# Gated mix: the output product moved from the middle to the end of TensorE's step, behind the gates

## The chip, the cores and the metric

The kernel runs on one core of one Trainium2 chip. The metric is the device time of one launch in microseconds (us), the median of several runs. The core has five engines that run side by side, each working off its own queue in order: TensorE (PE in the profile; PEld is its weight load), VectorE (DVE), ScalarE (ACT), GpSimd (POOL) and SyncE (SP, which issues DMAs here). They wait for one another through semaphores only.

## The reference, cut to what matters

The whole program is four transformer layers, each an attention and a feed-forward part, on 4096 tokens of 128 channels. The change lies in the first attention. Its last part mixes four branches (two FIR filters, the delta rule's result and the values) with gates that a small network computes from the input and from four statistics of each branch, per token and head:

```python
local_short = _fir(v_direct, fir_short_w)
local_long = _fir(v_direct, fir_long_w)
stats_vec = jnp.concatenate([_stats(local_short), _stats(local_long), _stats(delta_out), _stats(v_direct)], -1)
hs_exp = jnp.broadcast_to(hidden_states[:, :, None, :], (B, L, NH, HID))
gate_in = jnp.concatenate([hs_exp, stats_vec], -1)
h1 = jax.nn.gelu(gate_in @ mlp_w1 + mlp_b1, approximate=False)
logits = h1 @ mlp_w2 + mlp_b2
probs = jax.nn.softmax(logits / jnp.exp(log_temp), -1)
probs = FLOOR + (1.0 - 4.0 * FLOOR) * probs
o = probs[..., 0:1] * local_short + probs[..., 1:2] * local_long + probs[..., 2:3] * delta_out + probs[..., 3:4] * v_direct
o = o * jax.lax.rsqrt(jnp.mean(o * o, -1, keepdims=True) + EPS) * o_norm_w
return o.reshape(B, L, NH * DV) @ Wo
```

`_stats` gives mean, variance, mean of the absolute values and L2 norm over the 32 channels of a head.

## The kernel before, in words

The program runs its stages one after the other, with the activations kept on the core as xT (128 channels by 4096 tokens). `l0_attn` calls six functions in turn; the last is `gated_mix` (L574). It cuts the 4096 tokens into 8 blocks of 512 and takes them through a software pipeline of 11 steps, `at` = 0 to 10 (L621, L651). In step `at`, block `at` gets its statistics, block `at` - 1 its hidden layer and gates, block `at` - 2 its softmax and mix, and block `at` - 3 its norm, its output product and the addition to xT. Below, "step 4" is the step with `at` = 4. Steps 3 to 7 have all four parts; steps 1 and 2 have gates and no output product, step 8 has both and no statistics, steps 9 and 10 have no gates.

The order of the work is written out by hand, one loop over the steps for each engine. Nothing is planned by a program: an engine waits at its next instruction until the semaphores named there are reached, and everything behind it in its queue waits too. What each does in a full step, in the order of its queue:

- **TensorE** (L651 to L661): the hidden products of heads 0 and 1 of block `at` - 1 (L633, 128 by 128 weights w1a on the normalized input; L636, 32 rows of w1b on the turned statistics stF, which head 0 waits for). Then `output` (L647 to L649): it waits for o_ready, which ScalarE's norm_out sets, and multiplies wo by oF into psy. Then the four gates (L644, 128 by 32 weights w2 on h1), where gate h waits for the Gelu of head h, and behind gates 0 and 1 the hidden products of heads 2 and 3. Every product is f32 and shows as two instructions.
- **ScalarE** (L715 to L733): square_out (L668), the logits (L673), the absolute values (L678), root (L684), exponent (L688), squares (L693, L697), norm_out (L702), four Gelus (L709), norms (L713). Changes of function put table loads in between.
- **VectorE** (L835 to L855): means (L761, L763), mean_square (L768), absolutes (L772), normed (L776 to L782), logits (L786 to L790), variances (L796 to L799), weights (L803 to L810), weigh (L814 to L817), add_half (L823), finish (L832 and L833: it waits for y_ready, which the output product sets, and adds psy to xT), turn_stats (L826 to L829: it waits for norm_ready, which ScalarE's norms set, and turns the statistics into stF).
- **GpSimd** (L751 to L755): center (L741) and its half of the mix (L747, L749). SyncE loads the weights ahead of the loop and does nothing in it.

There is one h1 buffer for every second head, one ps_h bank likewise, and one oF; norm_out waits until the output product of the block before has read oF (L701).

Of the kernel before, what the change touches and what calls it, by code (L numbers as in the profile page):

```python
# [39 lines left out]
def at_least(engine, sem, n):  # L40

    if n > 0:
        engine.wait_ge(sem, n)
# [14 lines left out]
def cols(x, b, n=1):  # L58

    return x[:, bass.ds(b * SEQ, n * SEQ)]  # L60
# [73 lines left out]
def l0_attn(nc, xT, xnT, c, t):  # L134
# [10 lines left out]
    with ExitStack() as outer:  # L145
        ph = Phase(nc, outer, "l0a")
        k, v = ph.sb("k", [P, TOK]), ph.sb("v", [P, TOK])
        heads, tri = ph.sb("heads", [P, L0_H]), ph.sb("tri", [P, 3, L0_C])
        loaded = ph.sem("loaded")
        with nc.Block() as block:  # L150
            @block.sync
            def _(sp):
                sp.dma_start(heads[:], t["heads4"]).then_inc(loaded, 16)
                sp.dma_start(tri[:], t["tri32"]).then_inc(loaded, 16)
                sp.wait_ge(loaded, 16 * 2)
        clear(nc, ph.sems)
        with ExitStack() as inner:
            ph = Phase(nc, inner, "l0d")
            q, att, tt = (ph.sb(n, [P, TOK]) for n in ("q", "att", "tt"))
            beta = ph.sb("beta", [P, NSEQ * L0_N])  # L160
            delta_inputs(nc, xnT, t, q, k, v, att, tt, beta, heads, tri)
            short, long = ph.sb("short", [P, TOK]), ph.sb("long", [P, TOK])
            delta_inverse(nc, tt, t, v, short, long)
            delta_chunks(nc, q, k, v, att, tt, beta, heads, tri)
            delta_scan(nc, q, k, att, tt, heads)
            gated_mix(nc, xT, xnT, t, (short, long, k, v))
# [407 lines left out]
def gated_mix(nc, xT, xnT, t, branches):  # L574
# [4 lines left out]
    with ExitStack() as ctx:  # L579
# [20 lines left out]
        with nc.Block() as block:  # L600
            @block.sync
            def _(sp):
                loads = ((w1a, "w1a"), (w1b, "w1b"), (w2, "w2p"), (wo, "Wo"), (b1, "b1"), (b2, "b2p"), (temp, "temp"), (onorm, "onorm"))
                for dst, name in loads:
                    sp.dma_start(dst[:], t[f"L0_attn_{name}"]).then_inc(loaded, 16)
                sp.wait_ge(loaded, 16 * len(loads))
# [13 lines left out]
        live = lambda b: 0 <= b < NSEQ  # L620
# [7 lines left out]
        @block.tensor  # L628
        def _(pe):
            def hidden(b, h):  # L630
                n = b * H + h
                at_least(pe, h1_ready, n - 1)
                pe.matmul(ps_h[:, n % 2, :], w1a[:], cols(xnT, b), start=True, stop=False)  # L633
                if h == 0:
                    pe.wait_ge(st_ready, b + 1)
                pe.matmul(ps_h[:, n % 2, :], w1b[h * C:(h + 1) * C, :], stF[h * C:(h + 1) * C, b % 2, :], start=False, stop=True,  # L636
                          tile_position=(h * C, 0)).then_inc(h_ready, 1)

            def gate(b, h):
                n = b * H + h  # L640
                pe.wait_ge(h1_ready, n + 1)
                if h == 0:
                    at_least(pe, lg_ready, b - 1)
                pe.matmul(ps_l[h * C:(h + 1) * C, b % 2, :], w2[:], h1[:, n % 2, :], start=True, stop=True).then_inc(l_done, 1)  # L644

            def output(b):
                pe.wait_ge(o_ready, b + 1)  # L647
                at_least(pe, y_taken, b - 1)
                pe.matmul(ps_y[:, b % 2, :], wo[:], oF[:], start=True, stop=True).then_inc(y_ready, 1)  # L649

            for at in range(STEPS):  # L651
                if live(at - 1):
                    hidden(at - 1, 0)
                    hidden(at - 1, 1)
                if live(at - 3):
                    output(at - 3)
                if live(at - 1):
                    for h in range(H):
                        gate(at - 1, h)
                        if h + 2 < H:  # L660
                            hidden(at - 1, h + 2)  # L661

        @block.scalar
        def _(act):
# [1886 lines left out]
```

## Time and profile before

| | us |
|---|---|
| runs shown (3) | 3817.58, 3819.42, 3830.89 |
| median | 3819.42 |
| profiled execution, its own time | 3811.48 |
| span of its records | 3809.7 |
| the gated mix's loop in it, 555.9 to 772.6 | 216.7 |

The profiled execution is a run of its own, 7.9 us below the median of the three. Times in the rows count from the first record of the span. Over the whole span the page gives PE 76% busy, DVE 55%, ACT 46% and POOL 31%; matmuls are pipelined and their ends are modelled, so a busy PE is not one at its peak. PEclk is the mean clock that the chip's throttle granted to TensorE, as a share of full speed; it has two levels, 0.5 (1.2 GHz) and 1.0 (2.4 GHz), and a stretch that shows a value in between had both.

### The profile page before, as it was taken

To read this page: it belongs to the slowest core of one execution; us is meant where nothing else is said; L and a number is where in the kernel's file an instruction comes from. 1 tells how busy PE (TensorE), PEld (TensorE's weight loads), DVE (VectorE), ACT (ScalarE), POOL (GpSimd) and SP (SyncE) were. 2 spreads that over 40 slices of the span, in tenths; PEclk is the share of its full clock that TensorE was granted. 3 is DMA by queue.
4 is the path that set the end of the run, shared out by engine and by line. 5 is a ranking of instruction groups with operands and counts; after the bars stand their busy time and mean duration, and the time that the engine had idled before them with its cause. 6 is when DMAs were issued, how large, how long until landed. Compare 5 with 4: busy or idle time off the path is not lost. (4 is left out here: it accounts for less than half of the span.)

```text
span 3809.7 us, 48847 instructions
## 1 busy us (share of the span) xinstructions
PE 2879.6 (76%) x15668; PEld 1375.4 (36%) x15668; DVE 2108.0 (55%) x3822; ACT 1768.5 (46%) x3765; POOL 1172.8 (31%) x1105
## 2 busy tenths in 40 slices
PE   5767677646888688876788867548999499986688
PEld 2447671121222244442344433333444022222333
DVE  3455636734677266652466633445555388872577
ACT  4422245541565566654476753431223157776222
POOL 0023232312343288860488810132000433300000
PEclk8878887775798899998899988868999579998799
DMA  1033000004221000000000000000000312200000
GB/s 37 0 58 59 0 3 0 0 9 75 50 55 27 20 1 2 2 2 6 19 2 2 1 7 0 5 26 1 0 0 0 59 45 47 49 17 0 21 0 22
DMA packets 87297, 69.51 MB, mean 18 GB/s; under 512 B 42936, under 2 KB 80592, under 8 KB 86832
## 3 DMA queue, kind: packets, MB, share of 16 engines
q1 hardware_dynamic: 87088, 66.93, 8.5%
q8 instruction: 106, 1.74, 0.2%
q14 instruction: 103, 0.84, 0.1%
HBM read 47.51 MB, written 19.40 MB: 18 GB/s over the span
## 5 line engine op out<-in xcount | busy, mean ns | idle before, releaser
L1192 DVE TENSOR_REDUCE l3a_mx<-l3a_psa 128x1 f32<-128x512 f32 x512 | 320.3, 684 | 106.8 <-PE l3a_psa L1041 103.3
L1131 ACT ACTIVATE l3a_pt<-l3a_pss 128x512 f32<-128x512 f32 x512 | 270.4, 600 | 88.5 <-PE l3a_pss L1051 84.4
L1189 DVE CUSTOM_DVE_ANT_0 l1a_psa<-l1a_psa,l1a_maskw 128x384 f32<-128x384 f32 (+3 forms) x512 | 238.8, 520 | 128.1 <-PE l1a_psa L1041 126.2
L2058 PE MATMUL l1l_psm<-l1l_w,l1l_h 128*128 128x512 f32 x512 | 261.9, 636 | 36.3 <-POOLq L2275 33.8
L1131 ACT ACTIVATE l1a_pt<-l1a_pss 128x256 f32<-128x256 f32 (+3 forms) x512 | 189.7, 447 | 150.7 <-PE l1a_pss L1051 147.7
L2160 ACT ACTIVATE l1l_p<-l1l_pss,l1l_bias,l1l_rn 128x128 f32<-128x128 f32 x512 | 227.4, 454 | 32.7 <-DVE l1l_bias L2229 14.1
L1626 ACT ACTIVATE l2fx_sg<-l2fx_psa 128x512 f32<-128x512 f32 (+1 forms) x136 | 81.2, 597 | 244.0 <-PE l2fx_psa L1571 243.9
L2282 POOL TENSOR_TENSOR l1l_rn<-l1l_ss,l1l_half 128x16 f32<-128x16 f32 x64 | 187.1, 2924 | 9.7 <-issue 9.1
L2294 POOL TENSOR_TENSOR l1l_turnable<-l1l_prod 128x256 f32<-128x256 f32 x256 | 180.2, 725 | 31.1 <-issue 30.6
L2209 DVE TENSOR_REDUCE l1l_ss<-l1l_sq 128x8 f32<-128x512 f32 x128 | 87.4, 685 | 156.2 <-ACT l1l_sq L2143 155.8
L1041 PE MATMUL l3a_psa<-l3a_kst,l3a_qst 48*128 48x512 bf16 x512 | 145.6, 423 | 30.9 <-DMA l3a_kst<-l3a_scratch 24.3
L2219 DVE TENSOR_TENSOR l1l_prod<-l1l_psm,l1l_tables 128x1024 f32<-128x1024 f32 x128 | 156.7, 1224 | 16.1 <-issue 13.0
L1041 PE MATMUL l1a_psa<-l1a_kst,l1a_qst 48*128 48x384 bf16 (+3 forms) x512 | 127.3, 359 | 35.7 <-DMA l1a_kst<-l1a_scratch 24.5
L1673 DVE TENSOR_TENSOR l2fx_lt<-l2fx_sg,l2fx_psb 128x512 f32<-128x512 f32 x128 | 88.0, 687 | 116.8 <-PE l2fx_psb L1571 113.8
L1226 POOL TENSOR_SCALAR_AFFINE_SELECT l1a_pt<-l1a_pt 128x512 f32<-128x512 f32 x128 | 81.1, 634 | 227.3 <-ACT l1a_pt L1131 224.7
L1051 PE MATMUL l3a_pss<-l3a_qst,l3a_kst 50*128 50x512 bf16 x512 | 125.8, 394 | 23.3 <-ACT l3a_pt L1131 23.2
L1066 PE MATMUL l3a_pso<-l3a_pt,l3a_v 128*32 128x512 f32 x1024 | 137.7, 611 | 0.0
L1051 PE MATMUL l1a_pss<-l1a_qst,l1a_kst 50*128 50x256 bf16 (+3 forms) x512 | 112.7, 337 | 32.6 <-ACT l1a_pt L1131 25.7
L1593 PE MATMUL l2fx_pso<-l2fx_gated,l2f_wo 128*128 128x512 f32 x256 | 132.1, 596 | 2.6 <-DVE l2fx_gated L1680 2.6
L2306 POOL TENSOR_TENSOR l1l_p<-l1l_p,l1l_r 128x1024 f32<-128x1024 f32 x64 | 121.3, 1895 | 40.1 <-DVE l1l_r L2234 29.5
L2058 PEld LDWEIGHTS l1l_psm<-l1l_w,l1l_h 128*128 128x128 f32 x512 | 89.4, 194 | 121.3 <-issue 75.7
L1016 POOL MEMSET l3a_kst<- 128x12288 bf16 x1 | 10.3, 10342 | 371.7 <-POOLq L50 371.7
(530 smaller groups left out, 6571.3 us busy)
## 6 DMA issues: line engine op xcount, KB each, us to landing
l1a_scratch<-l1a_parts SPq DMA_DIRECT2D x8, 768.0 KB, 3.5
l1a_qst<-l1a_scratch SPq DMA_DIRECT2D x96, 64.0 KB
l1a_kst<-l1a_scratch SPq DMA_DIRECT2D x96, 64.0 KB
l3a_scratch<-l3a_parts SPq DMA_DIRECT2D x8, 768.0 KB, 3.3
l3a_qst<-l3a_scratch SPq DMA_DIRECT2D x96, 64.0 KB
l3a_kst<-l3a_scratch SPq DMA_DIRECT2D x96, 64.0 KB
l0t_w<-in_L_attn_toeplitz SPq DMA_DIRECT2D x32, 80.0 KB, 2.1
l_a_scratch<-l0d_tt SPq DMA_DIRECT2D x1, 2048.0 KB, 6.3
```

The source lines that it names most:

```text
L1041: pe.matmul(ps_a[:, (n * G + g) % RING, 0:width(qt)], qst[rows, s % NSTACK, i, qt * P:(qt + 1) * P], kst[rows, s % NSTACK, i, 0:width(qt)] ...
L1051: pe.matmul(ps_s[:, (n * G + g) % RING, q_from(kt):SEQ], kst[rows, s % NSTACK, i, kt * P:(kt + 1) * P], qst[rows, s % NSTACK, i, q_from(kt ...
L1066: mm = pe.matmul(ps_o[32 * g:32 * (g + 1), q_from(kt):SEQ], v[:, s % 2, kt, half * G + g, e, :, :].rearrange("p a d -> p (a d)"), pt[:, n ...
L1131: act.activation(pt[:, n % NPT, g, q_from(kt):SEQ], ps_s[:, (n * G + g) % RING, q_from(kt):SEQ], ACT.Exp, scale=SCALE).then_inc(exped, 1)
L1189: dve.tensor_tensor_reduce(ps_a[:, (n * G + g) % RING, 0:wd], ps_a[:, (n * G + g) % RING, 0:wd], maskw[:, SEQ - wd:], 1.0, -3e38, ALU.add, ...
L1192: dve.tensor_reduce(of, ps_a[:, (n * G + g) % RING, 0:wd], AX.X, ALU.max).then_inc(a_taken, 1)
L1593: pe.matmul(ps_o[:, r, :], O, gated[0:m, n % NBUF, :], start=(u == 0), stop=(u == NU - 1 and not more)).then_inc(out_done, 1)
L2058: mm = pe.matmul(ps, h[:, b % 2, first:first + P], w[:, part * INNER:(part + 1) * INNER], start=True, stop=True)
L2160: act.activation(p[:, n % 2, e, i, :], ps_s[:, e, i, :], ACT.Exp, bias=bias[:, n % 2, e, i:i + 1], scale=rn[:, n % 4, 2 * i + e:2 * i + e ...
L2219: dve.tensor_tensor(prod[:, which].rearrange("p a (h d) -> p a h d", d=D), ps.unsqueeze(1).to_broadcast([P, 2, H, D]), tables[:, qt, which ...
L2282: pool.tensor_tensor(rn[:, n % 4], ss[:, n % 4], half[:], ALU.pow).then_inc(rn_ready, 1)
L2294: tt = pool.tensor_tensor(out[:, :, u, :], straight[:, :, u, :], crossed[:, :, 1 - u, :], ALU.add)
```

## The change

In TensorE's loop over the steps, `output(at - 3)` is moved from between the first two hidden products and the gates to the end of the step, behind the last gate. The two conditions on `at - 1` become one. The instructions, their operands and their waits stay the same, and so do the queues of all other engines.

```diff
@@ -652,13 +652,12 @@
                 if live(at - 1):
                     hidden(at - 1, 0)
                     hidden(at - 1, 1)
-                if live(at - 3):
-                    output(at - 3)
-                if live(at - 1):
                     for h in range(H):
                         gate(at - 1, h)
                         if h + 2 < H:
                             hidden(at - 1, h + 2)
+                if live(at - 3):
+                    output(at - 3)
```

## Rows read from the trace of the kernel before

**Rows 1.** Busy time by stretch: engines' us (instructions), PEclk, DMA share, GB/s.
```profile
555.90:772.60 216.70, 134.48 (x208) 30.61 (x208) 146.61 (x208) 111.80 (x178) 68.21 (x56) 0.72 0.00 0
```
**Rows 2.** Waits of the loop: us in total, times, longest us.
```profile
PE l0g_psy L649 <- ACT l0g_of L702: 57.8, 8, 9.0
ACT l0g_h L709 <- PE l0g_psh L636: 55.2, 16, 5.4
```
**Rows 3.** Timeline of step 4: start, us, engine, line, count, [idle before <-releaser].
```profile
651.45 2.07 PE L649 MATMUL l0g_psy<-l0g_of,l0g_wo 128*128 128x512 f32 x2 [8.34 <-ACT l0g_of L702]
652.71 1.27 ACT L709 ACTIVATE l0g_h<-l0g_psh,l0g_b 128x512 f32<-128x512 f32 x2
653.46 1.92 PE L644 MATMUL l0g_psl<-l0g_h,l0g_w 128*32 128x512 f32 x2
...
660.12 0.68 DVE L833 TENSOR_TENSOR main_xT<-main_xT,l0g_psy 128x512 f32<-128x512 f32 x1
...
661.13 0.69 ACT L709 ACTIVATE l0g_h<-l0g_psh,l0g_b 128x512 f32<-128x512 f32 x1 [2.40 <-PE l0g_psh L636]
...
662.85 1.12 PE L633 MATMUL l0g_psh<-main_xnT,l0g_w1a 128*128 128x512 f32 x2
...
663.54 0.71 DVE L829 STREAM_TRANSPOSE l0g_stf<-l0g_st 128x512 f32<-128x512 f32 x1 [2.75 <-ACT l0g_st L713]
```
**Rows 4.** Timeline from there to the first gate of step 5.
```profile
672.42 0.23 DVE L790 TENSOR_TENSOR l0g_pr<-l0g_lgk,l0g_total 128x64 f32<-128x64 f32 x1
...
675.12 0.71 ACT L702 ACTIVATE l0g_of<-l0g_ot,l0g_onorm 128x512 f32<-128x512 f32 x1
...
677.14 1.26 ACT L709 ACTIVATE l0g_h<-l0g_psh,l0g_b 128x512 f32<-128x512 f32 x2
...
677.88 1.92 PE L644 MATMUL l0g_psl<-l0g_h,l0g_w 128*32 128x512 f32 x2
```
**Rows 5.** Busy time, first gate to last Gelu's start, steps 1 to 8.
```profile
577.05:585.33 8.28, 8.28 (x13) 2.00 (x14) 0.62 (x3) 1.21 (x3) 0.00 (x0) 0.74 0.01 2
600.03:611.84 11.81, 11.81 (x13) 2.47 (x14) 6.78 (x11) 1.22 (x2) 4.07 (x3) 0.50 0.00 0
628.60:636.71 8.11, 8.11 (x14) 1.83 (x14) 6.97 (x10) 1.21 (x3) 4.08 (x3) 0.76 0.00 1
653.46:661.13 7.67, 7.67 (x14) 1.81 (x14) 6.85 (x10) 1.21 (x2) 4.08 (x3) 0.81 0.00 0
677.88:685.29 7.41, 7.41 (x14) 1.81 (x14) 6.86 (x10) 1.21 (x2) 4.08 (x3) 0.84 0.00 0
702.06:709.33 7.27, 7.27 (x14) 1.73 (x14) 6.42 (x10) 1.21 (x3) 4.08 (x3) 0.85 0.01 3
726.08:733.29 7.21, 7.21 (x14) 1.67 (x14) 6.72 (x10) 1.21 (x3) 4.08 (x3) 0.86 0.00 0
743.32:750.46 7.14, 7.14 (x13) 1.60 (x14) 4.58 (x5) 1.21 (x2) 2.67 (x2) 0.87 0.00 0
```
**Rows 6.** Busy time in stops of PE: ahead of step 2's, 4's, 1's gates.
```profile
591.78:600.03 8.25, 0.00 (x1) 0.00 (x0) 5.49 (x5) 4.55 (x9) 3.56 (x4) 0.50 0.00 0
...
643.11:653.46 10.35, 2.01 (x4) 0.50 (x3) 7.35 (x11) 6.73 (x12) 4.06 (x4) 0.65 0.00 1
573.57:577.05 3.48, 0.00 (x1) 0.00 (x1) 2.02 (x1) 3.05 (x5) 0.76 (x1) 0.50 0.00 0
```
**Rows 7.** Timeline, end of step 2: its last Gelu, the product behind its last gate.
```profile
611.84 0.69 ACT L709 ACTIVATE l0g_h<-l0g_psh,l0g_b 128x512 f32<-128x512 f32 x1 [5.16 <-PE l0g_psh L636]
...
614.42 1.62 PE L633 MATMUL l0g_psh<-main_xnT,l0g_w1a 128*128 128x512 f32 x2
```
**Rows 8.** Timeline, step 1: its first Gelus.
```profile
576.31 1.26 ACT L709 ACTIVATE l0g_h<-l0g_psh,l0g_b 128x512 f32<-128x512 f32 x2
```
**Rows 9.** Timeline, behind step 8: mean_square, root, and step 8's last Gelu.
```profile
750.46 0.69 ACT L709 ACTIVATE l0g_h<-l0g_psh,l0g_b 128x512 f32<-128x512 f32 x1 [2.40 <-PE l0g_psh L636]
...
751.70 0.69 DVE L768 TENSOR_REDUCE l0g_ms<-l0g_osq 128x16 f32<-128x512 f32 x1 [3.65 <-ACT l0g_osq L668]
...
754.37 0.31 ACT L684 ACTIVATE l0g_rms<-l0g_ms,l0g_eps 128x16 f32<-128x16 f32 x1
```

## The prediction

> **What bounds the kernel now.** The profile is read from the stage inwards. The stretches first: the gated mix takes 216.70 us of the span, and in it TensorE's mean granted clock is 0.72 [rows 1], so the change can act on 5.7% of the time, and no engine is full there: DVE is busy 146.61 us, PE 134.48. It is a loop of eleven steps bound by waits, so the second view is who waits for whom: PE stands 57.8 us in front of the output product L649 until ScalarE has written oF, and ScalarE stands 55.2 us in front of the Gelus until PE has made their sums [rows 2]. The third is one full step in order of time (step 4, `at` = 4). In it the output starts at 651.45, the first gate at 653.46, the last Gelu at 661.13, the finish L833 at 660.12 and turn_stats L829, DVE's last instruction of the step, at 663.54 [rows 3]. The reader is to see the ring: turn_stats, DVE's means and logits up to L790 (672.42), ScalarE's exponent, squares and norm_out, the table load and first Gelu (677.14), the next first gate (677.88) [rows 4], then gates, hidden products and Gelus in turn, the norms, and turn_stats again. From turn_stats to the next first gate is 14.34 us, from there to the last Gelu 7.67 (step 4), from there to turn_stats 2.41; the three sum to the 24.4 us of a step. PE's wait in front of the output lies beside the first 14.34 and is no slack of the ring.
>
> The fourth view puts the eight stretches from first gate to last Gelu side by side [rows 5]. Steps 1 and 2 have no output product; they take 8.28 us at clock 0.74 and 11.81 us at 0.50. Steps 3 to 8 have one just ahead of the first gate; they take 8.11, 7.67, 7.41, 7.27, 7.21 and 7.14 at 0.76 to 0.87. The work in all eight is the same: four gates, two hidden pairs, two Gelus to wait for. 0.50 is the lower level (1.2 GHz), and only step 2 never left it.
>
> **The change, part by part.** Only PE's order changes. No instruction is added or removed, no DMA, SP or POOL instruction is moved or passed; POOL's centering waits for DVE's means and moves along with them.
>
> *The output leaves the place ahead of the gates.* Gain: none. The first gate needs the first Gelu. In step 1, with nothing ahead of it, it starts 0.74 us after that Gelu's start (576.31 [rows 8] to 577.05 [rows 5]); in step 4, behind the output, 0.75 (652.71 to 653.46 [rows 3]). So the output sits wholly in the time of the table load and the first Gelu; what it holds back is 0.01 us a step, costed at nothing. Were that cover gone, up to 2.01 us a step would be there to win (651.45 to 653.46).
>
> *The gates lose the product that ran before them.* In steps 3 to 8 PE will stand still from the second hidden product's end to the first gate. In step 4 that is 643.11 to 653.46, 10.35 us, of which 2.01 are now the output [rows 6]. No row shows a full step in the new order; the nearest are steps 1 and 2, which bound it. Low: as step 1, 8.28 us, that is 0.17, 0.61, 0.87, 1.01, 1.07 and 1.14 more than now, 4.87 over six steps. High: as step 2, 11.81 us, 3.70, 4.14, 4.40, 4.54, 4.60 and 4.67 more, 26.05. A gain is excluded, since the gates start when they did and no faster clock than now can follow from less work ahead of them. Of the two, step 2 is nearer: PE had done nothing for 8.25 us before it and the clock was at 0.50, while before step 1 the stop was 3.48 us [rows 6]; the coming stops are of the first kind, and longer.
>
> The Trainium skill (TensorE: Matmul & The Clock Gate, Part 1) says that the low clock is the default and that sustained matmul work soon releases it, at a moment that varies from run to run. By it every new step would be like step 1, which is the low bound; step 2 disagrees for 11.81 us of matmuls with no gap in PE's busy time, though the varying moment is borne out by steps 3 to 8, where the rise came earlier in each.
>
> *The output now ends the step.* DVE is in order: finish L833 stands ahead of turn_stats L829, and now waits for the output behind the last gate. Behind finish are queued turn_stats and the next step's means; behind these POOL, ScalarE's exponent and PE's next hidden pair. Low (clock up): from the last Gelu to PE's first free place behind the last gate is 661.13 to 662.85, 1.72 us; the output costs what L633, of the same shape, takes in that place, 1.12; finish 0.68 [rows 3]; together 3.52 against 2.41 now, so turn_stats comes 1.11 later. The wait of 2.75 us that DVE has there for the norms covers none of it, since the norms are done first. High (clock down): step 2 has 611.84 to 614.42, 2.58 us, and a product of 1.62 behind it [rows 7]; with 0.68 this is 4.88, 2.47 later. Steps 3 to 7 have a turn_stats: 5.55 or 12.35 us.
>
> *Step 8* has no turn_stats; behind finish stands mean_square L768 of 0.69 us, and ScalarE's root follows. Root now starts 754.37 - 750.46 = 3.91 us after the last Gelu [rows 5, 9]; then 3.52 + 0.69 = 4.21 or 4.88 + 0.69 = 5.57: 0.30 or 1.66 later. Steps 9 and 10 have no gates, and there the output stands where it stood.
>
> *Other waits.* norm_out waits for the output of the step before, which ends some 11 us ahead of it (663.97 against 675.12 [rows 4]); the next w1a product goes back by the output's 1.12, but its partner waits for turn_stats anyway. Both at nothing; the cover is the 14.34 us.
>
> **The sum.** Low: 5.55 + 4.87 + 0.30 = 10.7 us. High: 12.35 + 26.05 + 1.66 = 40.1 us. I take two thirds of the way, four steps like step 2 and two like step 1: 10.7 + 0.667 x 29.4 = 30 us. The reason for not taking all six is that in steps 3 to 7 the rise came at a different point each time. Against the profiled execution's own 3811.48 us this is 3842; that execution lies 7.9 us below the median of the three runs, 3819.42, and the forecast for the median is 3819.4 + 30 = **3850 us**. About 0.5%, 19 us, is what a measurement of this kernel can tell from no change.
>
> **Rivals.**
> - *Only the late finish counts; the clock rises early in each step, as in step 1.* +10.7 us, 3830, inside what counts as no change. For it: step 1, and that the clock rises in six of six steps now. Against: step 2, and the long stops. This is also what the skill's rule gives.
> - *The other side: the output does hold the gates.* The wait rows would allow it: PE has stood before the output, and behind it the gates of steps 3 to 7 show no wait of their own. If the first gate could start when the output now does, six steps gain 2.01 each, 12.1, less 5.85 for the late finish: -6.2 us, 3813. It decides from 1.11 us of hold per step upwards. Against: 0.75 beside 0.74 us, a hold of 0.01.
> - *turn_stats is not on the ring.* DVE waits 2.75 us before it, which could swallow the delay: 3819. Against: that wait ends with the norms at a fixed distance behind the last Gelu, and the output ends later still; and everything up to the next first gate follows turn_stats without a free place on both engines at once.
> That the change doesn't do what it says has no room: it is only the order of one engine's queue.
>
> **How the numbers follow.** Forecast (most steps low): 0.67, from +19 to +41 us. Finish alone: 0.24, +7 to +19. turn_stats off the ring: 0.04. Gates held: 0.05. The first is slower by over 0.5%, and I give slower 0.67. All of the second and third, and most of the fourth, are within 0.5%: 0.30. For faster by over 0.5% the hold would have to be three times its bound; 0.03 for that and for scatter of the runs. The range begins inside the second case, at +8 (3827), and ends at +44 (3863): the high bound of 40 and a few us for the scatter of the runs, which spans 13 us in the three shown.
>
> **What would show it right or wrong.** Each step of the new profile from first gate to last Gelu: near 11.8 us at clock 0.50 in most of steps 3 to 8 and never under 7.1; if all stay near 8, the second case holds. The wait of DVE ahead of finish, now only in the last step, should stand in steps 3 to 8, ended by L649; turn_stats should wait for the norms no longer, and start 3.5 to 4.9 us after the last Gelu instead of 2.41. From turn_stats to the next first gate 14.3 us must remain; if it shrinks, the third rival takes part. First gates 0.74 us after the first Gelu's start would show that no gain came; less would prove the gates rival. The forecast is wrong if the output's new place, right behind the gates, brings the clock up earlier in the following step, or if the clock comes up in steps 3 to 8 at once.

## The result and the profile after

| us | before | changed |
|---|---|---|
| median of 5 runs | 3826.98 | 3852.28 |
| range of the runs | 3817.58 to 3830.89 | 3847.59 to 3863.24 |
| profiled execution, its own time | 3811.48 | 3848.79 |
| its span | 3809.7 | 3847.1 |
| the stage in it: the gated mix from the memset of its statistics to the next stage's, ends read to 0.1 us | 223.9 | 254.1 |

The ratio of changed to before is 1.0076, with a 95% interval of 1.0051 to 1.0100: slower by 25 us in the medians, 29 in the means, 19 to 38 by the interval. The kernel before counts two more runs here, so its median is no longer the 3819.42 that stands ahead of the prediction.

The two profiled executions lie 37.3 us apart, and only 30.2 of that is in the stage that was changed. The part ahead of it was 6.1 us shorter and the part behind it 13.3 us longer, in code that is the same. Across the eight profiled executions of this study the part behind the stage takes from 3036.0 us (before) to 3070.6 (the second experiment). The busy time of that part in these two, with the columns of [rows 1]:

```profile
773.70:3809.70 3036.00, 2353.84 (x13348) 1019.21 (x13348) 1698.91 (x3242) 1471.25 (x3303) 977.27 (x934) 0.87 0.08 18
789.70:3860.30 3070.60, 2388.41 (x13348) 1028.01 (x13348) 1700.61 (x3242) 1471.24 (x3303) 977.32 (x934) 0.86 0.08 18
```

Over the same 13348 instructions PE is busy 34.6 us longer, as much as the part itself, while VectorE's and ScalarE's busy times agree within 2 us. So the scatter lies with TensorE, whose mean granted clock is 0.87 in the first and 0.86 in the second; why it differs there was not tried. Because of this scatter the stage, and not the span, is compared below.

The busy time by stretch of the changed kernel, with the columns of [rows 1]: first the loop, then each step from its first gate to its last Gelu's start, steps 3 to 8.

```profile
549.80:796.60 246.80, 151.81 (x208) 34.35 (x208) 147.06 (x208) 111.90 (x178) 68.18 (x56) 0.64 0.00 0
622.46:630.55 8.09, 8.09 (x13) 1.81 (x14) 6.37 (x9) 1.21 (x3) 4.08 (x3) 0.76 0.00 1
648.55:660.36 11.81, 11.81 (x13) 2.47 (x14) 6.25 (x9) 1.21 (x2) 4.07 (x3) 0.50 0.00 0
679.68:691.49 11.81, 11.81 (x13) 2.47 (x14) 6.25 (x9) 1.21 (x3) 4.08 (x3) 0.50 0.00 0
710.60:722.41 11.81, 11.81 (x13) 2.47 (x14) 6.26 (x9) 1.21 (x2) 4.08 (x3) 0.50 0.00 1
741.42:749.76 8.34, 8.34 (x13) 2.02 (x14) 6.26 (x9) 1.22 (x2) 4.08 (x3) 0.74 0.00 0
761.04:772.85 11.81, 11.81 (x13) 2.47 (x14) 3.98 (x4) 1.21 (x3) 2.67 (x2) 0.50 0.00 0
```

Against [rows 1] and the last six of [rows 5]: the loop's clock fell from 0.72 to 0.64, and PE's busy time grew by 17.3 us over the same 208 instructions. Four of the six stretches now take the 11.81 us that only step 2 took before, at the lower clock level from end to end. The other two take 8.09 and 8.34. The reader is to see that nothing between 8.4 and 11.8 occurs here: either the clock rose early in the stretch (0.76 and 0.74 in the mean), or it did not rise in it at all (0.50).

Who waits for whom in the loop, in us in total, times, longest:

```profile
ACT l0g_h L708 <- PE l0g_psh L636: 74.0, 16, 5.4
PE l0g_psl L644 <- ACT l0g_h L708: 66.1, 8, 10.3
DVE main_xT L832 <- PE l0g_psy L649: 50.3, 7, 12.0
```

Against [rows 2], PE's stop of 57.8 us has moved from the output to the first gate, where it is still beside the ring. The Gelus' wait for PE grew from 55.2 to 74.0 us: those 18.8 us are on the ring. VectorE's wait for the output, which stood only at the end before (2.9 us at L833), now stands in six steps as well.

Step 4 of the changed kernel in order of time (code behind the moved lines stands one line higher than before):

```profile
647.81 1.26 ACT L708 ACTIVATE l0g_h<-l0g_psh,l0g_b 128x512 f32<-128x512 f32 x2
648.55 1.92 PE L644 MATMUL l0g_psl<-l0g_h,l0g_w 128*32 128x512 f32 x2 [10.35 <-ACT l0g_h L708]
...
660.36 0.69 ACT L708 ACTIVATE l0g_h<-l0g_psh,l0g_b 128x512 f32<-128x512 f32 x1 [5.17 <-PE l0g_psh L636]
...
662.36 0.31 ACT L712 ACTIVATE l0g_st<-l0g_sumsq 128x64 f32<-128x64 f32 x1
...
662.95 1.57 PE L649 MATMUL l0g_psy<-l0g_of,l0g_wo 128*128 128x512 f32 x2
...
664.56 0.69 DVE L832 TENSOR_TENSOR main_xT<-main_xT,l0g_psy 128x512 f32<-128x512 f32 x1 [9.27 <-PE l0g_psy L649]
665.34 0.71 DVE L828 STREAM_TRANSPOSE l0g_stf<-l0g_st 128x512 f32<-128x512 f32 x1
...
679.68 1.91 PE L644 MATMUL l0g_psl<-l0g_h,l0g_w 128*32 128x512 f32 x2 [10.34 <-ACT l0g_h L708]
```

Against [rows 3] and [rows 4]: the first gate starts 0.74 us after the first Gelu, so nothing was won there. The norms are done at 662.67, and turn_stats no longer waits for them but starts behind finish, 4.98 us after the last Gelu instead of 2.41. From turn_stats to the next first gate it is 14.34 us, as before.

Added up over the steps, in us:

| step | gates' stretch, before to after | last Gelu to turn_stats (step 8: to root), before to after |
|---|---|---|
| 3 | 8.11 to 8.09 | 2.41 to 3.66 |
| 4 | 7.67 to 11.81 | 2.41 to 4.98 |
| 5 | 7.41 to 11.81 | 2.42 to 4.77 |
| 6 | 7.27 to 11.81 | 2.41 to 4.68 |
| 7 | 7.21 to 8.34 | 2.41 to 3.66 |
| 8 | 7.14 to 11.81 | 3.91 to 5.59 |
| sum | +18.9 | +11.4 |

The two sums make 30.3, against the stage's 30.2.

### The profile page after: what moved, and what is told of

Read it like the earlier page. It is cut to its first block and busy times, and to the rows that moved or that the text cites. A ratio compares the mean times of both kernels' runs of the same rounds, so it can differ in the third digit from the quotient of the medians.

```text
span 3847.1 us, 48847 instructions
## 1 busy us (share of the span) xinstructions
PE 2907.6 (76%) x15668; PEld 1379.3 (36%) x15668; DVE 2109.5 (55%) x3822; ACT 1768.8 (46%) x3765; POOL 1172.7 (30%) x1105
```

## The experiments

The theory is that the changed kernel lost two separate things: the clock, since no product runs ahead of the gates, and the time by which finish holds turn_stats. The rivals stand in the expectations. Each kernel's ratio is against the kernel before on the same chip. Where a kernel has extra products, their result goes to a buffer of its own (`ps_d`) in PSUM, the memory that TensorE's sums go to, and is used by nothing.

### A second copy of the output product in the old place

```diff
                     hidden(at - 1, 1)
+                    if live(at - 3):
+                        pe.wait_ge(o_ready, at - 2)
+                        pe.matmul(ps_d[:], wo[:], oF[:], start=True, stop=True)
                     for h in range(H):
```

> The changed kernel with a second copy of the output product in the old place ahead of the gates, behind the same wait for oF, its result unused; the real one and the finish stay at the end. Read on the stretch from the first gate to the last Gelu and on the stage (from the memset of its statistics to the next stage's memset: 223.9 us before, 254.1 after). Theory (the changed kernel lost two separate things: 18.9 us because no product runs ahead of the gates and the clock rises later, 11.4 us because finish waits for the output behind the last gate): all six stretches back at 7.1 to 8.1 us, turn_stats still 3.6 us after the last Gelu, stage 223.9 + 5 x 1.25 + 0.3 = 230.5 us. Rival A (the late clock was the chance of that execution and not the product's absence): stretches again a mix of 8 and 11.8 us, stage 240 to 258. Rival B (the late finish alone makes the ring longer and the clock follows from it): stage stays near 254.

Ratio 1.0035 (1.0010 to 1.0060). The stage and the six stretches, steps 3 to 8, as above:

```profile
541.90:773.00 231.10, 140.75 (x220) 32.66 (x220) 148.10 (x210) 112.97 (x180) 68.24 (x56) 0.71 0.01 1
620.67:628.76 8.09, 8.09 (x14) 1.81 (x14) 6.37 (x9) 1.21 (x3) 4.08 (x3) 0.76 0.00 1
646.76:653.85 7.09, 7.09 (x14) 1.61 (x14) 6.25 (x9) 1.22 (x3) 4.08 (x3) 0.88 0.00 0
671.86:679.94 8.08, 8.08 (x14) 1.80 (x14) 6.24 (x9) 1.20 (x2) 4.08 (x3) 0.76 0.00 0
697.95:705.04 7.09, 7.09 (x14) 1.61 (x14) 6.25 (x9) 1.21 (x3) 4.08 (x3) 0.88 0.02 3
723.04:731.14 8.10, 8.10 (x14) 1.82 (x14) 6.25 (x9) 1.22 (x3) 4.08 (x3) 0.76 0.00 0
742.42:749.46 7.04, 7.04 (x13) 1.60 (x14) 3.98 (x4) 1.22 (x3) 2.67 (x2) 0.89 0.00 0
```

Step 4's second copy and its turn_stats, with the line numbers of this kernel:

```profile
644.76 2.08 PE L658 MATMUL l0g_psd<-l0g_of,l0g_wo 128*128 128x512 f32 x2 [8.35 <-ACT l0g_of L705]
...
657.51 0.71 DVE L832 STREAM_TRANSPOSE l0g_stf<-l0g_st 128x512 f32<-128x512 f32 x1
```

PE does more work than in the changed kernel, and the stage is 23.0 us shorter: 231.1 where 230.5 was expected. All six stretches are back at 7.0 to 8.1 us, none at the low level throughout. turn_stats stays 3.65 or 3.66 us behind the last Gelu in five steps. So the low clock of the changed kernel came from the missing product. The length of PE's stop alone does not explain it: here PE stood still for 8.35 us ahead of the copy and the stretch took 7.09, while step 2 of the kernel before, with a stop of 8.25 us [rows 6] and no product, took 11.81. What is left, 7.2 us above before, is the late finish with the clock up (5 x 1.25 = 6.2), 0.7 us of longer stretches (45.5 against 44.8) and some 0.3 in step 8. Rivals A and B fall, A with the third experiment's six short stretches as well.

### Finish one step later

```diff
-            for at in range(STEPS):
+            for at in range(STEPS + 1):
                 if live(at):
                     means(at)
...
-                if live(at - 3):
-                    finish(at - 3)
+                if live(at - 4):
+                    finish(at - 4)
```

> The changed kernel with VectorE's finish taken one step later, so that it never waits for the output. Theory: turn_stats again 2.4 us after the last Gelu in every step, no wait of VectorE for L649 except at the end, the stretches of the gates still a mix of about 8 and 11.8 us; the 11.4 us of the late finish go and the clock's part stays, stage 229 to 251 us, 243 if the mix is as in the changed kernel. Rival (finish fills idle time of VectorE and is not on the ring): stage stays near 254 with the same mix.

Ratio 1.0054 (1.0029 to 1.0079). The stage, then steps 1, 2, 3, 4 and 8:

```profile
546.90:789.70 242.80, 146.31 (x208) 32.97 (x208) 147.63 (x210) 112.98 (x180) 68.18 (x56) 0.67 0.01 1
574.18:585.06 10.88, 10.88 (x13) 2.28 (x14) 0.62 (x3) 1.21 (x3) 0.00 (x0) 0.55 0.01 2
599.76:611.58 11.82, 11.81 (x13) 2.48 (x14) 6.78 (x11) 1.22 (x3) 4.07 (x3) 0.50 0.00 0
628.33:636.23 7.90, 7.90 (x13) 1.81 (x14) 6.38 (x9) 1.21 (x2) 4.08 (x3) 0.78 0.00 1
652.99:663.76 10.77, 10.77 (x13) 2.26 (x14) 6.85 (x10) 1.21 (x2) 4.08 (x3) 0.56 0.00 0
...
755.91:766.42 10.51, 10.51 (x13) 2.26 (x14) 4.58 (x5) 1.21 (x2) 2.67 (x2) 0.57 0.00 0
```

The stage takes 242.8 us, 11.3 less than the changed kernel's, where the late finish had been put at 11.4; turn_stats stands 2.41 or 2.42 us behind the last Gelu in every step, and VectorE's wait for L649 is down to one of 2.3 us at the end. The six stretches grew by 16.2 us over before (61.0 against 44.8) and step 1's by 2.6; these 18.8 us are all that the stage lies above 223.9, and nothing of the late finish is left. The rival falls: finish is on the ring. That 242.8 meets the 243 expected for the changed kernel's mix is partly luck, since the mix is another one. Five of steps 3 to 8 take 10.5 to 10.8 us, with the clock rising late in the stretch. Step 1, whose code is the same in the kernel before, the changed one and the first three experiments, takes 10.88 us here and 8.25 to 8.28 in the other four. The same instructions in the same order can get the clock at different points, so a single step's stretch is not fixed by the code alone.

### Both together

> Both: the second copy ahead of the gates, and finish one step later; the real output stays at the end of the step. Theory: nothing else was lost by the new place, so the stage comes back to that of before, 223 to 225 us, and the run to no change. Rival (the output's place at the end costs by itself, as it stands ahead of the next hidden pair): about 1.1 us in each of five steps more, 229 us.

Its edit is the two diffs above. Ratio 0.9997 (0.9975 to 1.0019). The stage, and steps 3 and 8:

```profile
548.00:772.00 224.00, 139.46 (x220) 32.79 (x220) 147.70 (x211) 112.99 (x180) 68.21 (x56) 0.72 0.01 1
626.84:634.93 8.09, 8.09 (x14) 1.81 (x14) 6.37 (x9) 1.20 (x2) 4.08 (x3) 0.76 0.00 1
...
741.54:748.68 7.14, 7.13 (x13) 1.60 (x14) 4.58 (x5) 1.22 (x2) 2.68 (x2) 0.87 0.00 0
```

224.0 us against 223.9, the same to the accuracy of the reading, with the real output still at the end of the step; steps 3 to 8 take 7.14 to 8.09 us. The two terms are the whole loss; the new place costs nothing beyond them, and the rival falls.

### Unused products in PE's stop, kernel before

If the stretch hangs on the clock at its start, raising the clock earlier should beat both kernels.

```diff
                 if live(at - 1):
                     hidden(at - 1, 0)
                     hidden(at - 1, 1)
+                    for _ in range(6 if 2 <= at <= 7 else 1):
+                        pe.matmul(ps_d[:], w1a[:], cols(xnT, at - 1), start=True, stop=True)
                 if live(at - 3):
                     output(at - 3)
```

> The kernel before, with products whose result is unused behind each first hidden pair, in PE's stop ahead of the output: six in steps 2 to 7, one in steps 1 and 8. Theory (the gates' stretch is set by the clock at its start): stretches of steps 2 to 7 near 6.2 us at clock close to 1.0 instead of 11.8 and 7.2 to 8.1, the other two little changed; stage 223.9 - 5.6 - 7 = 211 us, the run 0.3% faster. Rival (the products reach beyond the stop and hold the output and the gates): stretch from turn_stats to first gate longer than 14.34 us and the stage no shorter than 224.

Ratio 1.0028 (1.0008 to 1.0048), slower, and the stage took 233.1 us, 9.2 more than before. The expectation fell, and the rival's reason is not it either, since 14.34 or 14.35 us remain from turn_stats to the first gate in steps 3 to 7. Step 2's stretch, the unused products of step 3, the stop behind them, and step 3's stretch; then step 3's output and first gate:

```profile
597.47:603.74 6.27, 6.27 (x13) 1.56 (x14) 5.76 (x10) 1.21 (x2) 4.08 (x3) 1.00 0.00 0
610.08:615.50 5.42, 5.42 (x13) 2.20 (x12) 4.88 (x7) 1.78 (x4) 4.14 (x4) 1.00 0.00 0
615.50:618.51 3.01, 0.00 (x0) 0.00 (x1) 0.63 (x1) 2.99 (x8) 0.00 (x0) 1.00 0.00 0
620.51:631.26 10.75, 10.75 (x13) 2.26 (x14) 6.98 (x10) 1.21 (x2) 4.08 (x3) 0.56 0.00 1
...
618.51 1.12 PE L650 MATMUL l0g_psy<-l0g_of,l0g_wo 128*128 128x512 f32 x2 [3.01 <-ACT l0g_of L705]
620.51 1.92 PE L645 MATMUL l0g_psl<-l0g_h,l0g_w 128*32 128x512 f32 x2 [0.87 <-ACT l0g_h L712]
```

Step 2 does what was expected, 6.27 us at full clock. In step 3 the six products run at full clock in 5.42 us, too fast for the stop, and leave 3.01 us in which PE does nothing. The output still runs at full clock behind it in step 3 (1.12 us; by step 7 it takes 1.33), but the first gate runs at the low level. Steps 3 to 7 all take 10.55 to 10.75 us, worse than with no unused products at all. The output stands right ahead of the gates in these steps, as in the kernel before, so that alone does not bring the clock up early: what PE did before it counts too. Whether the clock is lost to the stop of 3 us could be settled by filling it.

### The stop filled

The same edit, with seven products in step 2 and nine in steps 3 to 7.

> The kernel before with more unused products in PE's stop: seven in step 2, nine in steps 3 to 7, one in steps 1 and 8. With six, PE stood still for 3.01 us ahead of the output and the granted clock was back at 0.50 by the second product behind the first gate. Theory (the stretch is set by the clock at the first gate, and a stop shortly ahead of it loses it): nine products of 0.9 us end within 0.5 us of the output, the clock stays up, stretches of steps 2 to 7 near 6.3 us, stage about 211 us, the run 0.3% faster. Rival (the clock falls again between output and gate, or the products come late and hold the output): stretches of 7 us and more or a longer way from turn_stats to the first gate, stage 220 or above.

Ratio 0.9964 (0.9947 to 0.9982). The stage, steps 3 and 8:

```profile
549.70:761.10 211.40, 165.97 (x316) 47.99 (x316) 147.81 (x211) 113.01 (x180) 68.33 (x56) 0.87 0.01 1
623.02:629.29 6.27, 6.27 (x13) 1.56 (x14) 5.71 (x9) 1.21 (x2) 4.08 (x3) 1.00 0.00 1
...
731.49:737.76 6.27, 6.27 (x13) 1.56 (x14) 4.58 (x5) 1.21 (x2) 2.67 (x2) 1.00 0.00 0
```

Step 3's output and first gate:

```profile
621.02 1.13 PE L650 MATMUL l0g_psy<-l0g_of,l0g_wo 128*128 128x512 f32 x2 [0.45 <-ACT l0g_of L705]
...
623.02 1.05 PE L645 MATMUL l0g_psl<-l0g_h,l0g_w 128*32 128x512 f32 x2 [0.87 <-ACT l0g_h L712]
```

211.4 us where 211 was expected, with steps 2 to 8 at 6.27 or 6.28 us and clock 1.00. Three more products a step (one more in step 2) turned a loss of 9 us into a gain of 12.5. The stop ahead of the output is now 0.45 us, and one of 0.87 between output and first gate is left; these the clock outlasted. With a median of 3806.18 us against 3820.33 for the kernel before on the same chip, this kernel beats both.

### The same in the changed kernel

The edit is again that one, ahead of the gates of the changed kernel, with seven products in step 2, ten in steps 3 to 7, three in step 8.

> The changed kernel with unused products in PE's stop ahead of the gates: seven in step 2, ten in steps 3 to 7, three in step 8. Theory (the order of output and gates costs the gates nothing once the clock is up; the late finish stays): stretches of steps 2 to 7 near 6.3 us, turn_stats 3.66 us after the last Gelu, stage 211 + 5 x 1.25 + 0.3 = 218 us. Rival (the gates need the output ahead of them in another way than through the clock): stretches stay at 8 to 12 us, stage 240 or above.

Ratio 0.9989 (0.9967 to 1.0012). The stage, steps 4 and 8, and step 4's first gate:

```profile
543.00:760.80 217.80, 170.59 (x330) 51.06 (x330) 148.19 (x210) 112.99 (x180) 68.31 (x56) 0.89 0.01 1
640.58:646.86 6.28, 6.28 (x13) 1.57 (x14) 5.79 (x9) 1.22 (x3) 4.08 (x3) 1.00 0.01 3
730.98:737.25 6.27, 6.27 (x13) 1.56 (x14) 3.98 (x4) 1.22 (x2) 2.67 (x2) 1.00 0.00 0
...
640.58 1.05 PE L645 MATMUL l0g_psl<-l0g_h,l0g_w 128*32 128x512 f32 x2 [1.58 <-ACT l0g_h L711]
```

217.8 us, as expected, 6.4 above the last kernel: the late finish alone, with turn_stats again 3.65 or 3.66 us behind the last Gelu. The order of output and gates matters to the gates only through the clock.

Each stage above is from one profiled execution. As a share of 3820 us, its differences from 223.9 would give ratios of 1.0079 for the changed kernel and 1.0019, 1.0049, 1.0000, 1.0024, 0.9967 and 0.9984 for the six experiments; each lies inside the interval that 5 to 12 runs gave.

## Why the prediction was right

The forecast was 3850 us by a loss of 30; measured were 3852.28 and, in the stage, 30.2. That the two medians meet within 3 us is partly luck: the forecast stood on 3819.42, and against the five runs of the kernel before, with 3826.98, the loss is 25.3. The 27 and 23 runs of the kernel before that were taken beside the experiments have medians of 3820.10 and 3820.33, nearer to what the forecast stood on. Point by point:

- **Nothing won at the first gate.** Right: 0.74 us behind the first Gelu in all six steps, so the rival in which the output held the gates falls.
- **The gates without the output ahead.** Right in mechanism, and inside the bounds: two thirds of the way between them is 19.0 us, measured 18.9. That it is so near is chance, as the next point says; the second experiment has 16.2 for the same order on PE. Step 2 of the kernel before was the row that told it, as the only step in which PE went from a long stop straight to the gates. The first and second experiments show it as a cause: one product put back ahead of the gates brings the short stretches back, and without it five of six stay long when finish is out of the way.
- **The split of four low steps and two early ones** was met exactly in the profiled execution, and that is chance: nothing in the rows of before gave that split, and the second experiment has other stretches. The bounds of 11 to 40 us were the firm part.
- **The late finish.** Right in place, slightly low in size: 3.52 us with the clock up was measured as 3.66, since the handovers from PE to VectorE and from finish to turn_stats had been left out. With the clock down 4.88 was forecast and 4.68 to 4.98 measured. The term with step 8's came to 11.4, where two thirds of the way is 11.3; that nearness rests on the same split.
- **turn_stats on the ring.** Right: 14.33 or 14.34 us to the next first gate in every step, and with finish moved nothing but the stretches' own growth was left (18.8 of 18.9 us).
- **The Trainium skill's rule**, by which sustained matmul work soon releases the clock (TensorE: Matmul & The Clock Gate, Part 1), would have given the low bound, and the runs disagree with it here: four stretches of 11.81 us without a gap in PE's busy time stayed at 0.50 throughout. Its other statement, that the moment varies from run to run, agrees with step 1, whose same code took 8.28 us in the kernel before and 10.88 in the second experiment.

What the prediction did not foresee is that the parts of the program around the stage differ by more from execution to execution, in TensorE's busy time, than either of its terms is long; the median of five runs moved by 25 us and the stage by 30, and the interval holds both.

## What to carry to other kernels

A short product that seems to sit idly in the middle of a queue may be what brings TensorE's clock up for the work behind it; look at the granted clock of the stretches with and without it before moving it, and at whether the trace already holds a step that lacks it. Where an engine drains a result in order, moving the producer to the end of its step moves everything behind the drain, so move the drain one step later with it. Raising the clock with unused products paid in steps 2 to 8 where they ended 0.45 to 1.58 us ahead of the next product; ending 3.01 us early they made it worse.

## What was not expected of the hardware

Two things. In step 3 of the fourth experiment the clock was up at 1.00 through a stop of 3.01 us and through the output behind it, was down at the first gate, and then took most of a 10.75 us stretch to come back. Stops of 0.45 and 0.87 us in the fifth experiment, and of 1.58 us in the sixth, it outlasted.

And 11.81 us of gates and hidden products without a gap in PE's busy time can leave the clock at the low level: so in four of six steps of the changed kernel, and in step 2 of the kernel before, the changed one and the first three experiments (11.81 or 11.82 us). With one more 128 by 128 product (1.7 to 2.1 us) ahead of them the stretch took 7.04 to 8.11 us in all eighteen steps of the kernel before, the first and the third experiment. In steps 3 to 7 of the fourth the output stood in that place too, and the stretch took 10.55 to 10.75 us. What decides between these was not tried.
